# Adding four partial strips of a small MLP: selector products on TensorE, or transpositions and a VectorE reduction

**Profiler page.** How to read it: one execution, slowest core, us unless ns; L and a number is a source line. 1 busy time by engine, 2 the same in 40 slices (tenths; PEclk the granted TensorE clock), 3 DMA queues, 4 the chain that set the end, 5 groups by cost and what they waited for, 6 DMA issues and landing times.

```text
span 245.6 us, 4849 instructions
## 1 busy us (share of the span) xinstructions
PE 210.6 (86%) x1743; PEld 158.7 (65%) x1752; DVE 172.2 (70%) x402; ACT 148.0 (60%) x277; POOL 138.4 (56%) x135
## 2 busy tenths in 40 slices
PE   6759879796667699999999999999999999999900
PEld 2446545683545368787788788866676666899900
DVE  3789999999999999989886774321205030479892
ACT  2372999998897994599647825541111114598940
POOL 2119229739999767989779999110105010026993
PEclk9988999889999999999999999999999999999995
DMA  6899994023200200004940325000000000000198
GB/s 191 322 379 413 410 422 177 1 55 118 84 6 0 85 3 0 0 3 130 382 176 0 83 90 171 0 3 3 1 3 3 0 3 0 3 0 4 65 306 312
DMA packets 12454, 27.06 MB, mean 110 GB/s; under 512 B 992, under 2 KB 3088, under 8 KB 11536
## 3 DMA queue, kind: packets, MB, share of 16 engines
q1 hardware_dynamic: 11856, 26.24, 29.9%
q10 hardware_dynamic: 576, 0.53, 0.6%
HBM read 22.57 MB, written 4.19 MB: 109 GB/s over the span
## 4 chain that ended last, share of the span: by engine, by line
PE 48%; DVE 16%; ACT 15%; POOL 7%; issue 7%; DMA 3%; SPq 1%; POOLq 1%; DVEq 0%; ACTq 0%
PE bank L1226 15%; PE bank L1277 7%; PE bank L1250 6%; PE bank L1199 5%; DVE TOP L844 5%; PE bank L1117 5%; DVE MX L788 4%; POOL X L546 4%; DMA W<-in_fside_BxS2xS_dram 3%; PE bank L1150 3%; PE bank L1177 2%; PE bank L1287 2%; DVE XN L851 2%; ACT AQ L616 2%; ACT WQ L616 2%
## 5 line engine op out<-in xcount | busy, mean ns | idle before, releaser
L1226 PE MATMUL bank<-YT,GATE 128*128 128x256 f32 x256 | 62.8, 384 | 0.0
L1226 PEld LDWEIGHTS bank<-YT,GATE 128*128 128x128 f32 x256 | 45.8, 190 | 7.1 <-issue 2.2
L788 DVE TENSOR_REDUCE MX<-bank 128x4 f32<-128x512 f32 x48 | 31.3, 683 | 2.1 <-PE bank L1117 1.9
L468 POOL TENSOR_TENSOR RSB<-VAR,NHALF 128x4 f32<-128x4 f32 x5 | 5.1, 1012 | 40.7 <-DVE VAR L985 40.7
L486 POOL TENSOR_TENSOR W<-W,S_ROW 128x512 f32<-128x512 f32 x16 | 20.9, 1335 | 1.2 <-ACT S_ROW L594 1.2
L509 POOL TENSOR_TENSOR X<-X,Z 128x512 f32<-128x512 f32 x16 | 20.6, 1303 | 0.8 <-DVE Z L935 0.6
L525 POOL TENSOR_TENSOR X<-X,BET_ROW 128x512 f32<-128x512 f32 x16 | 20.9, 1333 | 0.0
L761 DVE BATCH_NORM_STATS2 ST<-X 128x6 f32<-128x512 f32 x26 | 16.4, 680 | 3.8 <-DMA X<-in_x_dram 3.1
L468 POOL TENSOR_TENSOR S<-RT,HALF 128x4 f32<-128x4 f32 (+1 forms) x8 | 6.8, 856 | 20.5 <-DVE RT L815 20.5
L1199 PE MATMUL bank<-WQT,XQT 128*128 128x512 bf16 x60 | 14.7, 379 | 2.7 <-ACT WQT L642 1.4
L702 ACT ACTIVATE GT<-bank,GBH 128x512 f32<-128x512 f32 x16 | 10.7, 681 | 10.5 <-PE bank L1226 10.5
(11 more groups left out here) (178 smaller groups left out, 501.3 us busy)
## 6 DMA issues: line engine op xcount, KB each, us to landing
D<-in_L_ffn_d_w_dram SPq DMA_DIRECT2D x2, 4096.0 KB, 19.3
out_dram<-X SPq DMA_DIRECT2D x16, 256.0 KB, 3.6
X<-in_x_dram SPq DMA_DIRECT2D x3, 1024.0 KB, 10.5
W<-in_fside_BxS2xS_dram SPq DMA_DIRECT2D x3, 1024.0 KB, 9.8
DW<-in_ctx_dram SPq DMA_DIRECT2D x4, 512.0 KB, 5.8
W<-in_fside_BxS2xS_dram SPq DMA_DIRECT2D x4, 256.0 KB, 7.2
GATE<-in_L_ffn_gate_w_dram SPq DMA_DIRECT2D x1, 1024.0 KB, 8.3
AGG<-in_L_ffn_agg_w_dram SPq DMA_DIRECT2D x1, 1024.0 KB, 5.3
```

What stands on the lines that cost most here:

```text
L468: pool.tensor_tensor(dst, src, exponent, ALU.pow).then_inc(done, 1)
L788: dve.tensor_reduce(dst, ps[acc.bank[(kind,) + at_]][:, :].rearrange("p (c q) -> p c q", q=P), AX.X, ALU.max, apply_absolute_value=True).t ...
L1226: ins = pe.matmul(ps[acc.bank["gate", b, m]][:, half], GATE[:, c, m * P:(m + 1) * P], YT[b][:, c, half], start=(c == 0), stop=(c == C - 1) ...
```

**Old kernel.**

- time, median of 3 runs (lowest to highest): 247.33 us (246.95 to 247.44)
- profiled execution: 247.4 us, its span 245.6 us
- PE busy (matmul): 210.6 us, 86% of the span
- DVE busy: 172.2 us, 70%
- ACT busy: 148.0 us, 60%
- mean granted TensorE clock: 0.972 of full speed
- chain that ended last: PE 48%, DVE 16%, ACT 15%, POOL 7%, issue 7%, DMA 3%
- chain, 149.8 to 214.4 us: gate (line 1226) 32.4%, deep (1277) 25.2%, wide (1250) 22.5%, fold (1287) 7.4%

**Computes.**

```python
x_norm = layer_norm(x, in_gamma, in_beta)
thought = x_norm[:, -1, :] @ agg_w + agg_b            # fold 0
for _ in range(K_STEPS):                              # K_STEPS = 4
    t = layer_norm(thought, pn_gamma, pn_beta)
    t = gelu(t @ d1_w + d1_b)
    thought = thought + (t @ d2_w + d2_b)             # folds 1 to 4
broadcast = (thought @ bc_w + bc_b)[:, None, :]       # fold 5
gate = sigmoid(x @ gate_w + gate_b)
out = layer_norm(x + gate * broadcast, out_gamma, out_beta)
```

**Patch.**

`fold` becomes four transpositions against the identity, which fill a whole bank with 4 chunks of 4 strips of 32 columns; VectorE adds the four strips of each chunk with one `tensor_reduce` into a new tile FOLD, and `th` and `bt` read FOLD in place of the bank. SEL, its reduction and its semaphore are gone. `link` makes VectorE wait for its own instruction's semaphore. The order of the steps on all engines is as it was.

```diff
-        SEL = at("SEL", [B + 1], F32)
+        FOLD = at("FOLD", [C, B + 1], F32)
...
-            dve.wait_ge(ident_ready, 2)
-            dve.tensor_reduce(SEL[:], IDENT[:].rearrange("p (q r) -> p r q", q=4)[:, 0:B + 1], AX.X,
-                              ALU.add).then_inc(sel_ready, 1)
...
-            per_chunk = lambda bank: bank[:, 0:C * (B + 1)].rearrange("p (c b) -> p c b", b=B + 1)[:, :, 0:B]
+
+            def folded(bank):
+
+                link(dve.tensor_reduce(FOLD[:], bank[:, :].rearrange("p (c g r) -> p c r g", c=C, g=4)[:, :, 0:B + 1], AX.X,
+                                       ALU.add))
+                return FOLD[:, :, 0:B]
...
-                    link(dve.tensor_tensor(AB[:], fold_bank(0)[:, 0:C * (B + 1)].rearrange("p (c b) -> p c b", b=B + 1)[:, :, B],
-                                           COLS[:, 8:12], ALU.add))
+                    first = folded(fold_bank(0))
+                    link(dve.tensor_tensor(AB[:], FOLD[:, :, B], COLS[:, 8:12], ALU.add))
                     dve.wait_ge(rsb_ready, 1)
-                    link(dve.tensor_tensor(TH[:], per_chunk(fold_bank(0)), bc(RSB[:]), ALU.mult))
+                    link(dve.tensor_tensor(TH[:], first, bc(RSB[:]), ALU.mult))
                     dve.tensor_tensor(TH[:], TH[:], cb(AB[:]), ALU.add).then_inc(th_ready, 1)
                 else:
                     dve.wait_ge(thb_done, n)
                     if n < K_STEPS:
-                        dve.tensor_tensor(TH[:], per_chunk(ps[0]), THB[:], ALU.add).then_inc(th_ready, 1)
+                        dve.tensor_tensor(TH[:], folded(ps[0]), THB[:], ALU.add).then_inc(th_ready, 1)
                     else:
-                        dve.tensor_tensor(LHS[:, :, 0:B], per_chunk(ps[0]), THB[:], ALU.add).then_inc(lhs_ready, 1)
+                        dve.tensor_tensor(LHS[:, :, 0:B], folded(ps[0]), THB[:], ALU.add).then_inc(lhs_ready, 1)
 
             def bt():
                 dve.wait_ge(ready["fold"], 2 * (K_STEPS + 2))
-                dve.tensor_tensor(BT[:], per_chunk(ps[0]), cb(COLS[:, 24:28]), ALU.add).then_inc(bt_ready, 1)
+                dve.tensor_tensor(BT[:], folded(ps[0]), cb(COLS[:, 24:28]), ALU.add).then_inc(bt_ready, 1)
...
             def fold(n, h):
 
-                pe.wait_ge(sel_ready, 1)
                 pe.wait_ge(rows_ready, 2 * n + h + 1)
                 for c in range(2 * h, 2 * h + 2):
-                    ins = pe.matmul(fold_bank(n)[:, c * (B + 1):(c + 1) * (B + 1)], ROWS[:, c * P:(c + 1) * P], SEL[:], start=True,
-                                    stop=True, skip_group_check=True)
+                    ins = pe.transpose(fold_bank(n)[:, c * P:(c + 1) * P], ROWS[:, c * P:(c + 1) * P], IDENT[:])
                 ins.then_inc(ready["fold"], 1)
```

More of the change, by code:

```diff
@@ L342, in flamingo_layer @@
         pool_chain, dve_chain = sem("pool_chain"), sem("dve_chain")
-        ident_ready, sel_ready, tanh_g_ready, rows_scaled = sem("ident_ready"), sem("sel_ready"), sem("tanh_g_ready"), sem("rows_scaled")
+        ident_ready, tanh_g_ready, rows_scaled = sem("ident_ready"), sem("tanh_g_ready"), sem("rows_scaled")
         var_ready, nb_ready, xn_ready = sem("var_ready"), sem("nb_ready"), sem("xn_ready")
```

**After the run.** The edit saved 0.56% of the run time.

The changed kernel takes 245.76 us (median of four runs, 245.65 to 245.77) against 247.14 us for the kernel before (246.83 to 247.44). The ratio is 0.9944, 95% interval 0.9926 to 0.9961: 0.4% to 0.7% faster, 1.38 us by the medians.

The account below looks back on a forecast made before the run. TensorE's work plus short VectorE waits was taken to bound the small MLP's stage; folds save 1.8 us, of which 1.1 us remain after the added reductions, giving 246.2 us, range 245.6 to 247.2.

Parts of the forecast that it names:

- TensorE bounds the stage: From 149.8 to 214 us, the small MLP: time is TensorE's work plus waits for short VectorE steps between.
- the gain reaches the end: After the last fold: the 1.1 us won should reach the end, as diagonals and output stage hang on that fold.
- four transpositions cost 0.49 us: At each of six folds: 0.49 us replaces eight passes of 0.79 us, 0.30 us less each, 1.8 us in all.
- the reduction takes 0.24 us: VectorE, ahead of each use of the folded strips: 80 elements from PSUM, about 0.24 us, 0.27 us with hand-over.
- it shows in full after folds 1, 3 and 5: Between fold and consumer: one gate step of 0.54 us is cover already used up, so the reduction's 0.27 us show.
- Folds 1, 3 and 5 were to win 0.03 to 0.1 us each: At folds 1, 3 and 5: net 0.03 to 0.1 us won each, with the reduction's 0.27 us showing.
- Fold 4 was to win 0.25 us: After fold 4: the next strips' load waits for the gate step to drain, hiding most of the reduction; 0.25 us won.
- 0.3 us each were forecast: After folds 0 and 2: GpSimd's power and three gate steps, respectively, cover the reduction; 0.3 us won each.
- the selector's own reduction at the start: At the kernel's start: this reduction was claimed to lie off the path.
- The way to a slower kernel: Reduction with hand-over takes 0.5 us or more, shows after four folds, loses some 1 us; ends at 247.9 us; slower 0.08.

**Why the prediction held, and where its sum was short.**

The main cause: the kernel is faster because the four transpositions of a fold take 0.44 us of TensorE's time where the eight selector passes took 0.79 us, in a stage where TensorE's order is the chain that ended last. The stage is that of the small MLP, from the first mean of its layer norm to the last gate step behind fold 5. With the reduction kept in both, transpositions shortened the stage by 2.19 us; the reduction, added alone to the kernel before, cost 0.85 us there and 0.92 us by the medians (247.88 against 246.96 us). What is left is 1.34 us in the traces and 1.38 us by the medians (245.76 against 247.14 us). The forecast was 246.2 us, 1.1 us less than the 247.33 us of the first three runs of the kernel before.

- That TensorE bounds the stage and the gain reaches the end was right. From the last gate step to the end both kernels take 32.6 us.
- That four transpositions cost 0.49 us, so that each fold saves 0.30 us and all six 1.8 us, was right in kind and too small in size. The 0.49 us was read from four transpositions right behind selector passes; in the changed kernel the same four, now behind transpositions, took 0.44 us, as the fold itself did (0.44 to 0.45 us at five of the six folds). The gate work behind the fold ran 0.10 us shorter too, which the sum did not have. Fold 2, with three gate steps behind it, therefore won 0.45 us, not 0.30 us. Over all folds, with the reduction in both kernels, it was 2.19 us, not 1.8 us. This is the term that was mis-sized. The trace of the kernel before had a better row: further on in the chain four float32 transpositions stand right behind a gate step, as the new fold's do, and take 0.44 us:

```profile
212.01 0.54 PE bank L1226 x2
212.55 0.44 PE bank L1301 x4
```

- That the reduction takes 0.24 us, 0.27 us with the hand-over, was right: 242 ns in the trace, and 0.27 us between a chain with it and one without.
- That it shows in full after folds 1, 3 and 5, where one gate step stands before the consumer, by a part after fold 4, and not at all after folds 0 and 2, was right, though at fold 4 the part was larger than forecast. Taken out (so that three of the four strips are not added), it gave 0.27 us at each of folds 1 and 3, 0.28 us at fold 5 and 0.18 us at and behind fold 4, of which the forecast had 0.05 us. With a second gate step behind folds 1 and 3 the kernel took 245.10 us, and the same move in the kernel with selector products gave 247.09 against 246.98 us, nothing.
- Folds 1, 3 and 5 were to win 0.03 to 0.1 us each. It was 0.08 us at each of folds 1 and 3 and 0.13 us at fold 5. Of the 0.45 us that the transpositions free at fold 1 or 3, 0.27 us go to the reduction, and 0.10 us are lost because the shorter gate step no longer covers VectorE's addition.
- Fold 4 was to win 0.25 us. It won 0.27 us, but as two misses that cancel: the transpositions freed more than 0.30 us and the reduction cost more than 0.05 us. Fold 0 won 0.33 us and fold 2 0.45 us, where 0.3 us each were forecast; fold 2 is the largest part of the 0.24 us by which the stage beat the forecast.
- That the selector's own reduction at the start lies off the path was right: with it kept the changed kernel took 245.62 us.
- The way to a slower kernel, with 0.5 us or more for the reduction over the strided bank and its hand-over, did not come about: the addition that reads the result starts 0.28 us after the reduction.

**What to carry to other kernels.**

Where one engine's order is the chain, price a trade with another engine by place: what leaves the chain counts everywhere, while what is added elsewhere counts only where the work between producer and consumer is shorter than the new latency. Here the same 0.27 us cost all of itself at three places of six, a part at one and nothing at two. When an engine becomes faster its own cover shrinks too, so a fixed order is worth setting anew: moving two of the steps that fill the gaps was worth another 0.5 to 0.7 us here, and was worth nothing before the change. And price an instruction from a row in which it stands behind the same kind of work as it will: here that row had 0.44 us and not 0.49 us.

**What the hardware showed.**

- A float32 transposition of 128x128 takes 0.11 us of a fold (0.44 us for four in a row) while one lasts 273 ns from start to its modelled end; a selector product with five columns costs two passes of 0.10 us each, though it moves five columns instead of 128. The Trainium skill, page "TensorE: Matmul & The Clock Gate", Part 4, has about 275 ns for one of 128x128 in bfloat16 within a kernel; the 273 ns of this case's trace, in float32, come within 1% of it.
- The gate step behind selector passes takes 0.54 us on the chain, the same step behind transpositions 0.43 us; four transpositions behind selector passes take 0.49 us, behind transpositions 0.44 us. A weight load of a selector pass lasts 192 ns and one of a transposition 142 ns. That the longer loads keep the loader behind would explain it; it was not tested by itself.
- VectorE's reductions from PSUM took 175, 242 and 683 ns for 16, 80 and 512 elements, so by an estimate from these three some 1 ns for each element over a fixed 160 to 170 ns. The Trainium skill, page "VectorE: DVE Perf Modes", the section on the TRN2 errata, has 120 cycles and one for each element at 0.96 GHz, by which (an estimate from that page) 80 elements would take 208 ns; the trace has 242 ns, and the measurement decides.
- Traces with the same work up to the first mean differed there by 0.53 us (151.75 and 151.22 us). In the later one the granted clock had fallen a second time (mean 0.73 at 45 to 50 us, against 1.00), and some 0.4 us of the lag arose in that stretch. That is a third of the effect studied here, so two single traces were best compared from a common step onwards.
